# Router logits with the router's weights stationary, in four column groups, and one transpose back

## The edit

The router's weights are padded with zeros from 8 to 32 columns (a memset on GpSimd; the load of the 8 columns now waits for the constants). Unit R0 multiplies with these weights stationary and x1T moving, the four token blocks into four groups of 32 PSUM partitions. ScalarE copies the result to SBUF, unit R1 is one transpose of it, and one exponential, of a strided view, takes the place of two. In the loop body the order at the end of the third group changes from `B9 S8 S9 R0 R1` to `B9 R0 S8 R1 S9`; in the last batch and the epilogue it stays.

```diff
-    "S5 B6 S6 LW B7 XN0 XN1 B8 S7 B9 S8 S9 R0 R1",
+    "S5 B6 S6 LW B7 XN0 XN1 B8 S7 B9 R0 S8 R1 S9",
...
-        wr = sb("wr", [P, CC, NE])
+        wr = sb("wr", [P, CC, P // TT])
+        turned_route = sb("turned_route", [P, P])
...
-            sp.dma_start(wr[:], router_w.rearrange("(k p) n -> p k n", p=P)).then_inc(weights_in, 16)
+            sp.wait_ge(const_done, 1)
+            sp.dma_start(wr[:, :, 0:NE], router_w.rearrange("(k p) n -> p k n", p=P)).then_inc(weights_in, 16)
...
                     elif name == "R":                                  # TensorE
-                        wait_read(pe, unit["XN", 0], b, per)
-                        apart(pe)
-                        wait_read(pe, unit["XN", 1], b, per)
-                        for t in range(2):
+                        if u == 0:
+                            wait_read(pe, unit["XN", 0], b, per)
+                            apart(pe)
+                            wait_read(pe, unit["XN", 1], b, per)
                             for c in range(CC):
-                                tt = 2 * u + t
-                                last = nc.tensor.matmul(pa[:, s, t * NE:(t + 1) * NE], x1T[:, c, tt * P:(tt + 1) * P],
-                                                        wr[:, c, :], start=(c == 0), stop=(c == CC - 1))
+                                for t in range(TT):
+                                    last = nc.tensor.matmul(pa[t * P // TT:(t + 1) * P // TT, s, 0:P], wr[:, c, :],
+                                                            x1T[:, c, t * P:(t + 1) * P],
+                                                            start=(c == 0), stop=(c == CC - 1))
+                        else:
+                            wait_read(pe, unit["R", 0], b, per)
+                            last = nc.tensor.transpose(pa[:, s, 0:P], turned_route[:], ident[:])
...
                     elif name == "R":                                  # ScalarE
                         act.wait_ge(unit_ready, ready)
-                        nc.scalar.activation(route[:, 2 * u:2 * u + 2, :].rearrange("p t e -> p (t e)"), pa[:, s, 0:2 * NE],
-                                             ACT.Exp, scale=-1.0)\
-                            .then_inc(unit_read[s], 1)
+                        if u == 0:
+                            last = nc.scalar.activation(turned_route[:], pa[:, s, 0:P], ACT.Copy)
+                        else:
+                            logits = pa[:, s, 0:P].rearrange("p (t e) -> p t e", t=TT)[:, :, 0:NE]
+                            last = nc.scalar.activation(route[:], logits, ACT.Exp, scale=-1.0)
+                        last.then_inc(unit_read[s], 1)
...
+            g_.memset(wr[:], 0.0)
```

## The computation

```python
x = L0_attn_x                                   # (4, 512, 256) f32
x = layernorm(x + attention(x))                 # 16 heads of 16, causal, k and v from a latent of 128; this is x1
x = layernorm(x + moe(x))

def moe(x):                                     # 8 experts, one per token
    route = sigmoid(x @ router_w)               # router_w (256, 8): logits (2048, 8)
    max_ind = argmax(route, axis=1)
    max_prob = route[max_ind]
    out = 0
    for e in range(8):
        h = silu(x @ gate_w[e]) * (x @ up_w[e])          # 256 -> 512
        out += where(max_ind == e, h @ down_w[e], 0)     # 512 -> 256
    return out * max_prob
```

## Where the time went without the edit

| what | value |
|---|---|
| time, median of 3 runs | 420.72 us (419.37 to 422.89) |
| profiled execution's own time / its span | 420.5 us / 418.7 us |
| TensorE (PE) busy | 360.7 us, 86% |
| weight loads (PEld) busy | 218.8 us, 52% |
| VectorE (DVE) busy | 258.1 us, 62% |
| ScalarE (ACT) busy | 171.0 us, 41% |
| GpSimd (POOL) busy | 141.2 us, 34% |
| mean granted TensorE clock | 0.946 of full speed |

### Profiler output for the unedited kernel

How to read it: one execution, slowest core, us unless ns; L and a number is a source line. 1 busy time by engine, 2 the same in 40 slices (tenths; PEclk the granted TensorE clock), 3 DMA queues, 4 the chain that set the end, 5 groups by cost and what they waited for, 6 DMA issues and landing times.

```text
span 418.7 us, 8396 instructions
## 1 busy us (share of the span) xinstructions
PE 360.7 (86%) x2290; PEld 218.8 (52%) x2291; DVE 258.1 (62%) x705; ACT 171.0 (41%) x329; POOL 141.2 (34%) x196
## 2 busy tenths in 40 slices
PE   1786976899797999889989986999799999999991
PEld 1553642456464656546546632666455666656651
DVE  4488684766887787888758963367624444344442
ACT  2211553657543666645555565433222222222220
POOL 2220441224721165522243344215422332233323
PEclk9958898989989899999889989999999999999997
DMA  5168066454467445655443464603311111111100
GB/s 156 62 225 213 19 219 223 153 177 129 140 202 216 118 162 164 213 180 173 139 128 89 153 229 136 192 25 103 114 53 32 39 39 38 47 46 32 41 2 0
DMA packets 37967, 50.47 MB, mean 121 GB/s; under 512 B 5424, under 2 KB 29107, under 8 KB 37939
## 3 DMA queue, kind: packets, MB, share of 16 engines
q1 hardware_dynamic: 34496, 44.68, 34.8%
q0 software_dynamic: 1872, 4.22, 2.8%
q10 hardware_dynamic: 1571, 1.23, 1.0%
HBM read 31.88 MB, written 17.33 MB: 118 GB/s over the span
## 4 chain that ended last, share of the span: by engine, by line
PE 63%; SPq 15%; issue 6%; DMA 6%; ACT 3%; DVE 2%; POOL 2%; POOLq 0%; ACTq 0%; DVEq 0%
PE pa L574 19%; SPq L447 12%; PE pb L574 8%; PE pv L725 8%; PE pb L692 6%; PE pa L661 6%; PE pa L555 5%; DMA down<-qk_stacks 3%; PE pb L585 2%; PE pa L663 2%; SPq L425 2%; ACT probs L880 2%; PE pa L756 1%; PE pa L732 1%; PE pv L568 1%
## 5 line engine op out<-in xcount | busy, mean ns | idle before, releaser
L880 ACT ACTIVATE probs<-pb 128x512 f32<-128x512 f32 x160 | 89.7, 596 | 54.6 <-PE pb L692 53.3
L1214 POOL TENSOR_SCALAR_AFFINE_SELECT probs<-probs 128x512 f32<-128x512 f32 x64 | 40.1, 643 | 118.9 <-ACT probs L880 118.8
L661 PE MATMUL pa<-down 96*128 96x256 bf16 (+3 forms) x256 | 67.6, 322 | 5.3 <-DMA down<-qk_stacks 2.3
L692 PE MATMUL pb<-down 99*128 99x512 bf16 (+3 forms) x256 | 60.6, 314 | 11.3 <-DMA down<-maxT 7.5
L725 PE MATMUL pv<-probs,vv 128*32 128x256 f32 (+3 forms) x512 | 49.2, 510 | 3.4 <-POOL probs L1214 3.4
L663 PE MATMUL pa<-causal,ident_b 128*128 128x128 bf16 x256 | 51.5, 232 | 0.0
L1228 POOL DMA_INDIRECT out_dram<-probs,zi x23 | 25.1, 1090 | 69.1 <-DVE probs L974 67.5
L574 PE MATMUL pa<-gate,probs 128*128 x92 | 43.6, 596 | 2.3 <-ACT probs L834 1.8
L574 PE MATMUL pb<-down,probs 128*128 x184 | 43.8, 381 | 1.5 <-ACT probs L840 1.5
L949 DVE TENSOR_TENSOR probs<-pa,probs 128x512 f32<-128x512 f32 x23 | 15.9, 690 | 47.2 <-PE pa L574 42.0
L574 PE MATMUL pa<-up,probs 128*128 x92 | 43.5, 595 | 0.1
(11 more groups left out here) (148 smaller groups left out, 499.2 us busy)
## 6 DMA issues: line engine op xcount, KB each, us to landing
qk_stacks<-part SPq DMA_DIRECT2D x84, 128.0 KB, 2.1
down<-qk_stacks SPq DMA_DIRECT2D x28, 384.0 KB, 4.5
gate<-L_ffn_gate_w_dram SPq DMA_DIRECT2D x8, 512.0 KB, 5.7
up<-L_ffn_up_w_dram SPq DMA_DIRECT2D x8, 512.0 KB, 5.4
down<-L_ffn_down_w_dram SPq DMA_DIRECT2D x8, 512.0 KB, 5.1
xs<-expert_rows SPq DMA_DIRECT2D x23, 129.0 KB, 2.1
x_in<-x_turned_dram SPq DMA_DIRECT2D x4, 512.0 KB, 5.5
xr<-L_attn_x_dram SPq DMA_DIRECT2D x4, 512.0 KB, 3.6
```

Source lines behind the costliest of these rows:

```text
L661: nc.tensor.matmul(dst[:, 0:w], q_stack[0:KS, hh_, qt * P:w], k_stack[0:KS, hh_, 0:w], start=True, stop=False)
L692: return nc.tensor.matmul(pb[:, u % 2, col:col + w], k_stack[0:KM, hh_, kt * P:(kt + 1) * P], q_stack[0:KM, hh_, kt * P:T], start=True, st ...
L880: nc.scalar.activation(probs[:, u, :], pb[:, u % 2, :], ACT.Exp, scale=SCORE_SCALE)\
L1214: return g_.affine_select(out=view, in_=view, pattern=[[0, k] for k in blocks] + [[1, P]], compare_op=ALU.is_ge, fill=0.0, base=0, channel ...
```

## On the chip

Slower: a run takes 1.6% more time than it did.

| what | before | after |
|---|---|---|
| time, median of 10 runs each | 420.66 us (415.86 to 424.26) | 426.0 us (421.73 to 428.39) |
| ratio | | 1.0165, 95% interval 1.0106 to 1.0223: slower |
| profiled execution's own time / span | 420.5 / 418.7 us | 424.41 / 422.7 us |
| TensorE busy / weight loads busy | 360.7 / 218.8 us | 357.4 / 213.8 us |
| mean granted TensorE clock | 0.946 | 0.942 |

The ratio compares the fast runs of both kernels (a run more than 1.5% above the fastest of its kernel is left out), while the medians take in all runs, so the ratio is not the quotient of the medians. TensorE works 3.3 us less, and the kernel takes longer: by 5.3 us between the medians, by some 7 us by the ratio. The profiled pair differs by 4.0 us in span.

The account below looks back on a forecast made before the run. The prediction took the middle batches as set by TensorE and VectorE in turn: 420.7 + 1.4 (middle batches) + 0 (last batch) + 0.4 (epilogue) = 422.5 us, taken as 422.2 since part may be absorbed, within 418.8 to 424.8.

Parts of the forecast that it names:

- M 0.85 us late: End of the third group, two middle batches: the maxima's transpose starts near 141.95 instead of 141.11 us, 0.85 us late, twice.
- The 80% of the delay: Middle batches: TensorE waits in order, so 80% of the two 0.85 us delays reaches the kernel's end, +1.4 us.
- The short product brings M forward by nothing: Middle batches: the router's product fills time in which TensorE would wait for VectorE's maxima anyway; about 0.8 us less work.
- In the last batch, where the order stays: Last batch: the order stays and the maxima's transpose is again held by VectorE, so the effect is 0.
- the token picks were to start 0.4 us later: Epilogue: ScalarE's copy goes ahead of the exponential's table load, so the picks and all that follows start some 0.4 us later.
- The product's passes were put at 0.9 us: Router's product on TensorE: sixteen passes at 0.06 us each take about 0.9 us, where the old product took 1.90.
- the transpose back: Router's work on TensorE: transposing the product's result back adds about 0.2 us.

## Review

### Why the prediction was wrong

The forecast was 422.2 us, between 418.8 and 424.8, most likely no change. Measured were 426.0 us and a ratio of 1.0165 (1.0106 to 1.0223).

**The main cause.** The new order puts R1, the second half of the router's work, ahead of S9, the last score unit, and VectorE follows the same list. So it makes R1's seven token-pick steps (139.76 to 141.44 us) before it reduces the maxima of S9, and M, the transpose of the maxima, on which TensorE waits in order, is late by 2.67 and 2.41 us in the two middle batches. With these seven steps alone moved back behind the maxima, and TensorE's order left as changed, the kernel took 419.69 us, ratio 1.001, so their place in the queue makes 1.55 of the 1.65%. With the whole order put back it took 415.51 us, ratio 0.993. With the old product and only the new order it took 430.13 us, ratio 1.0312.

**The step that failed.** The forecast had M 0.85 us late in each of the two middle batches, as S9 stands behind R1 and R1 waits for ScalarE's copy: "S9's product reaches VectorE near 140.2 and the reduction and four small steps take 1.6 us more. M starts near 141.95". This follows S9 from TensorE to VectorE and skips what VectorE's own queue holds ahead of it. M was 2.67 and 2.41 us late, and 1.82 and 1.58 us of that are the picks.

With the picks out of the way M was 0.85 and 0.83 us late, as in the forecast, but this match is luck in part. VectorE there waited 0.73 us for the product of S8, which stands behind the new R0, and S9's product was written (138.78 us) before S8's reduction was over (near 138.86). R1 and the copy, on which the forecast built the delay, held nothing; the two paths end within 0.1 us of each other.

**The term that was missing.** The sum had no term for the clock. In the change TensorE is idle for 3.32 us ahead of M, and the stage behind M takes 7.27 us at a mean clock of 0.67, where it takes 5.06 at 1.00. With the same wait filled with twelve idle products of 2.75 us together, M just as late, the stage ran at 1.00 and the ratio fell from 1.0165 to 1.0064. This agrees with the Trainium skill, page "TensorE: Matmul & The Clock Gate", section "What's actually happening": "the default state is throttled, and activity releases the throttle." But the kernel before, with no wait there, already had this stage at 0.74 and 6.61 us, and with the order alone changed an idle time of 3.04 us was followed by 0.75 and 6.53 us. So against the kernel before the lower clock behind M cost 0.66 and 0.85 us, and the filled wait gave back more than the change had lost there.

The profiled pair shows 5.1 us of wait, 1.5 us of clock behind M and 0.6 us in the epilogue, which together is the size of the loss by the ratio, some 7 us. In that pair 2.9 us came back in two later stages, where passes ran faster than before; whether the change has a part in that is open. The 80% of the delay that the forecast carried to the end mattered less than the delay itself: 80% of 5.1 us would have been 4.1 us, with the epilogue 425.2 us, outside the stated range as well.

**What held.** The short product brings M forward by nothing: with the order put back M stands 6.96 us after the PV product, before 6.95. In the last batch, where the order stays, the distance from the first PV product of the group to M is 7.40 us before and after. In the epilogue the token picks were to start 0.4 us later, as ScalarE's copy goes ahead of the exponential's table load: the load began 0.41 us later behind the product (the copy at 285.20 us, the load at 285.50), and the stretch grew by 0.62 us. The product's passes were put at 0.9 us and took 0.65; the transpose back was put at 0.2 us, without a row for it, and took 0.33.

**What held only for the place of M.** From the finding that a short product "does not bring M forward" the forecast took it that it is worth nothing in the middle batches. With the old order kept it is worth 0.7% (0.993, 0.9891 to 0.9969). One execution shows the stage behind M at full clock, 5.06 us in place of 6.61. What the product does to the clock was not settled: the old product with 128 moving columns in place of 8 had the same full clock in its profiled execution and a ratio of 0.9964 (0.9909 to 1.0018).

### What to carry to other kernels

Where all engines walk one list, moving a unit moves its steps on every engine: before a reorder, write down for each engine what then stands ahead of the step that the next wait needs, above all the small steps of an engine that looks idle on average. A wait on TensorE can cost a second time, by slower passes behind it; how much is read from the same stage in different executions (here 5.06 us at 1.00 and 7.27 us at 0.67), and compared with what the stage lost before the change (6.61 us at 0.74). Single executions lose clock in different stages, so only a timed kernel tells what such a gain is worth. A change that bundles a new form with a new order should be timed in both halves: here the form alone gained 0.7%, the order alone lost 3.1%.

### What the runs showed of the hardware that was not expected

Work without use made the kernel faster: twelve products of constants in a wait took the ratio from 1.0165 to 1.0064, with the granted clock of the stage behind them at 1.00 in place of 0.67.

The same 24 PV passes took 1.50 us behind M where that stage ran at 1.00 and 2.79 where it ran at 0.67 or 0.74, and a kernel's time goes with its mean clock from run to run: the kernel before had 415.18 us at 0.958 and 424.38 us at 0.934. The clock also falls where TensorE is nearly always busy. Before the change it worked for 6.84 of the 6.95 us ahead of M, and the stage behind ran at 0.74:

```profile
134.16:141.11 6.95, 6.84 (x55) 4.31 (x54) 6.75 (x20) 3.67 (x9) 1.86 (x3) 1.00 0.52 143
```

With 128 moving columns in place of 8 TensorE worked for 6.93 of 6.96 us there, and the stage behind ran at 1.00 in its one profiled execution. The reverse is on record too: with the picks moved behind the maxima, the same idle time of 1.49 us was followed by 1.00 in one middle batch and by 0.75 in the other. What brought the clock down in these stages was not found.
